# A fused recurrent layer on eight cores: the output stage in eight blocks of 256 columns instead of four of 512

### Which function is being tuned?

```python
# x: (8, 2048, 2048); HID = 5632
xn = layernorm(x)
# attention branch
Xn2 = layernorm(xn) * gamma + beta
Q, K, V = split(Xn2 @ W_in + b_in)
K, V = rotary(K), rotary(V)                    # first 1024 columns
A = 0.5 * sum_over_tokens(cos_sim(K) * cos_sim(V)) + 0.5
s = (A[:, None, :] * Q) @ W_out + b_out + xn
# feed-forward branch, weights are int32 with zero point 128
h = silu(qlinear(xn, wq_gate, s_gate)) * qlinear(xn, wq_up, s_up)
g = silu(qlinear(h, wq_down, s_down))
out = x + s * g
```

### Which lines change?

The output stage goes over 8 blocks of 256 columns. Down weights and output weights get two buffers each, of half the width and the same total size. The down weights of a block come in one transfer instead of four, with one subtraction and one spill. Each matmul writes 256 columns, and the evacuations and the x and output transfers are 256 columns wide. qtg keeps one buffer and is loaded for each group of each block.

```diff
-    wdB = F2.al("wdB", [128, NHT, 512], BF16)
-    woB = F2.al("woB", [128, NKT, 512], BF16)
+    wdB = [F2.al("wdB0", [128, NHT, 256], BF16),
+           F2.al("wdB1", [128, NHT, 256], BF16)]
+    woB = [F2.al("woB0", [128, NKT, 256], BF16),
+           F2.al("woB1", [128, NKT, 256], BF16)]
...
-        for j in range(4):
-            wd_seg_evt = [None] * 4
-            for s, (base, parts) in enumerate(SEGS):
-                w0 = [wd_seg_cons[s], wd_seg_spill[s]]
-                if j == 0:
-                    w0 = w0 + f1_done
-                if h == 0:
-                    ld = dma("gpsimd", wdB[:, base:base + 11, :],
-                             wd4[j, :, base:base + 11, :],
-                             wdlS[s], waits=w0)
...
-            wo_evt = dma("gpsimd", woB, wo4[j], woS,
-                         waits=f1_done + [wo_cons[0]])
+        for jc in range(8):
+            slt = jc % 2
+            w0 = [wd_cons[slt], wd_spill[slt]]
+            if jc < 2:
+                w0 = w0 + f1_done
+            if h == 0:
+                ld = dma("gpsimd", wdB[slt], wd4[jc], wdlS[slt], waits=w0)
+                sub = oneng("vector",
+                            lambda e, slt=slt: e.tensor_scalar(
+                                wdB[slt].rearrange("p k c -> p (k c)"),
+                                wdB[slt].rearrange("p k c -> p (k c)"),
+                                -128.0, None, ALU.add),
+                            sem=semV, waits=[ld])
+                wd_spill[slt] = dma("sync", wds4[jc], wdB[slt], swdS[slt],
+                                    waits=[sub])
+                wd_evt = sub
+            else:
+                wd_evt = dma("sync", wdB[slt], wds4[jc], wdl2S[slt], waits=w0)
+                wd_spill[slt] = None
+            wo_evt = dma("gpsimd", woB[slt], wo4[jc], woS[slt],
+                         waits=([wo_cons[slt]] + (f1_done if jc < 2 else [])))
...
-                    for s, (base, _) in enumerate(SEGS):
-                        ev = mm_group(psD,
-                                      [(hT[:, k, il * 128:(il + 1) * 128],
-                                        wdB[:, k, :], None)
-                                       for k in range(base, base + 11)],
-                                      waits=[wd_seg_evt[s]],
-                                      start=(s == 0), stop=(s == 3))
-                        wd_seg_cons[s] = ev
+                    ev = mm_group(psD,
+                                  [(hT[:, k, il * 128:(il + 1) * 128],
+                                    wdB[slt][:, k, :], psD[:, 0:256])
+                                   for k in range(NHT)],
+                                  waits=[wd_evt])
+                    wd_cons[slt] = ev
```

More of the change, by code:

```diff
@@ L53, in build_program @@
     b_in = nc.dram_tensor("b_in", [3 * D], F32, kind="ExternalInput").ap()
-    wo4 = nc.dram_tensor("wo4", [4, 128, NKT, 512], F32, kind="ExternalInput").ap()
+    wo4 = nc.dram_tensor("wo4", [8, 128, NKT, 256], F32, kind="ExternalInput").ap()
     b_out = nc.dram_tensor("b_out", [D], F32, kind="ExternalInput").ap()
@@ L59, in build_program @@
     wu4 = nc.dram_tensor("wu4", [NHT, 128, NKT, 128], I32, kind="ExternalInput").ap()
-    wd4 = nc.dram_tensor("wd4", [4, 128, NHT, 512], I32, kind="ExternalInput").ap()
+    wd4 = nc.dram_tensor("wd4", [8, 128, NHT, 256], I32, kind="ExternalInput").ap()
     s_g = nc.dram_tensor("s_g", [HID], F32, kind="ExternalInput").ap()
@@ L73, in build_program @@
     wus4 = nc.dram_tensor("wus4", [NHT, 128, NKT, 128], BF16, kind="Internal").ap()
-    wds4 = nc.dram_tensor("wds4", [4, 128, NHT, 512], BF16, kind="Internal").ap()
+    wds4 = nc.dram_tensor("wds4", [8, 128, NHT, 256], BF16, kind="Internal").ap()
     a_scr = nc.dram_tensor("a_scr", [1, D], F32, kind="Internal").ap()
@@ L183, in build_program @@
     swgS = [Sem(nc, "swg0"), Sem(nc, "swg1")]
-    wdlS = [Sem(nc, f"wdl{s}") for s in range(4)]
-    wdl2S = [Sem(nc, f"wdm{s}") for s in range(4)]
+    wdlS = [Sem(nc, f"wdl{s}") for s in range(2)]
+    wdl2S = [Sem(nc, f"wdm{s}") for s in range(2)]
     swdS = [Sem(nc, f"swd{s}") for s in range(4)]
-    woS = Sem(nc, "woS")
+    woS = [Sem(nc, "woS0"), Sem(nc, "woS1")]
     qtlS = Sem(nc, "qtlS")
@@ L707, in f1 @@
             wf_cons[sl] = lastg
-    wd_seg_cons = [None] * 4
-    wd_seg_spill = [None] * 4
-    wo_cons = [None]
+    wd_cons = [None, None]
+    wd_spill = [None, None]
+    wo_cons = [None, None]
     qt_cons = [None]
@@ L715, in build_program @@
     cmb_free = [None]
-    SEGS = [(11 * s, [(11 * s, 4), (11 * s + 4, 4), (11 * s + 8, 3)])
-            for s in range(4)]
     def f2c(h):
@@ L790, in f2c @@
+                    wd_cons[slt] = ev
                     last_bank = mm_group(psY,
                                          [(qtg[:, k, i4 * 128:(i4 + 1) * 128],
-                                           woB[:, k, :], None)
+                                           woB[slt][:, k, :], psY[:, 0:256])
                                           for k in range(NKT)],
                                          waits=[aq_evt, wo_evt])
-                    x_evt = dma("sync", x_ij[sl],
+                    wo_cons[slt] = last_bank
@@ L796, in f2c @@
+                    x_evt = dma("sync", x_ij[sl][:, 0:256],
                                 x_in[gi * 128:(gi + 1) * 128,
-                                     j * 512:(j + 1) * 512],
+                                     jc * 256:(jc + 1) * 256],
                                 xijS[sl], waits=[xij_free[sl]])
-                    bsw = [bs_loaded] if (h == 0 and j == 0 and il == 0) else []
+                    bsw = [bs_loaded] if (h == 0 and jc == 0 and il == 0) else []
                     vv = evac("vector", psD,
-                              lambda e, psD=psD, j=j: e.tensor_tensor(
-                                  ffnstg, psD,
-                                  s_dB[:, j * 512:(j + 1) * 512], ALU.mult),
+                              lambda e, psD=psD, jc=jc: e.tensor_tensor(
+                                  ffnstg[:, 0:256], psD[:, 0:256],
+                                  s_dB[:, jc * 256:(jc + 1) * 256], ALU.mult),
@@ L804, in f2c @@
                               semV, waits=bsw + [gs_free[0]])
                     sS = oneng("scalar",
-                               lambda e: e.activation(gstg, ffnstg, AF.Silu),
+                               lambda e: e.activation(gstg[:, 0:256],
+                                                      ffnstg[:, 0:256],
+                                                      AF.Silu),
                                sem=semS, waits=[vv, cmb_free[0]])
@@ L810, in f2c @@
                                 lambda e, sl=sl, gi=gi: e.activation(
-                                    xnstg, x_ij[sl], AF.Identity,
+                                    xnstg[:, 0:256], x_ij[sl][:, 0:256],
+                                    AF.Identity,
                                     scale=rstdA[:, gi:gi + 1],
@@ L814, in f2c, with comb @@
                                 sem=semS, waits=[x_evt, cmb_free[0]])
[L816 to L823, removed]
+                    def comb(e, psY=psY, sl=sl, jc=jc):
+                        vg(e, e.tensor_tensor(
+                            s1stg[:, 0:256], xnstg[:, 0:256],
+                            b_outB[:, jc * 256:(jc + 1) * 256], ALU.add))
+                        vg(e, e.tensor_tensor(s1stg[:, 0:256], s1stg[:, 0:256],
+                                              psY[:, 0:256], ALU.add))
+                        vg(e, e.tensor_tensor(s1stg[:, 0:256], s1stg[:, 0:256],
+                                              gstg[:, 0:256], ALU.mult))
+                        return e.tensor_tensor(ostg[sl][:, 0:256],
+                                               s1stg[:, 0:256],
+                                               x_ij[sl][:, 0:256], ALU.add)
                     vv2 = evac("vector", psY, comb, semV, waits=[sS, sS2])
@@ L828, in f2c @@
                                 out[gi * 128:(gi + 1) * 128,
-                                    j * 512:(j + 1) * 512],
-                                ostg[sl], outS[sl], waits=[vv2])
+                                    jc * 256:(jc + 1) * 256],
+                                ostg[sl][:, 0:256], outS[sl], waits=[vv2])
                     bank_free[id(psY)] = odone
                 qt_cons[0] = last_bank
-            wo_cons[0] = last_bank
     for h in range(2):
@@ L902 @@
         wv4=C(W_in[:, 2 * D:].reshape(16, 128, 4, 512).transpose(2, 1, 0, 3)),
-        wo4=C(W_out.reshape(16, 128, 4, 512).transpose(2, 1, 0, 3)),
+        wo4=C(W_out.reshape(16, 128, 8, 256).transpose(2, 1, 0, 3)),
         wg4=C(Wg.reshape(44, 128, 16, 128).transpose(0, 3, 2, 1)),
         wu4=C(Wu.reshape(44, 128, 16, 128).transpose(0, 3, 2, 1)),
-        wd4=C(Wd.reshape(4, 512, 44, 128).transpose(0, 3, 2, 1)),
+        wd4=C(Wd.reshape(8, 256, 44, 128).transpose(0, 3, 2, 1)),
```

### What does the profiler show before the change?

The page is one execution under the profiler, slowest core; times in us unless marked ns, Lnnn a source line. Parts: engine busy times, 40 slices in busy tenths (PEclk is TensorE's granted clock), DMA queues, the critical chain, the costliest instruction groups (busy, mean ns, idle before and its releaser), DMA issues.

```text
span 4205.1 us, 37758 instructions; the slowest of 8 cores (4113.1 to 4205.1 us)
## 1 busy us (share of the span) xinstructions
PE 3086.8 (73%) x13120; PEld 1347.6 (32%) x13120; DVE 1109.9 (26%) x1975; ACT 456.5 (11%) x802; POOL 118.1 (3%) x181
## 2 busy tenths in 40 slices
PE   1586694676795888888856574846999998766878
PEld 1232242332232333333322231312444443322323
DVE  3304644205631222222212222222222221222222
ACT  1311123211120000000000000000110000000000
POOL 0100000000000000000000000000000000000000
PEclk8698896798997888888877787968999999888777
DMA  3363312373205445445554627263222223244131
GB/s 79 92 124 70 71 28 80 89 132 79 62 1 148 103 101 109 111 100 108 113 119 124 132 84 165 69 152 108 71 81 71 81 77 97 91 125 130 56 120 48
DMA packets 171770, 399.03 MB, mean 95 GB/s; under 512 B 35777, under 2 KB 101441, under 8 KB 159809
## 3 DMA queue, kind: packets, MB, share of 16 engines
q0 software_dynamic: 23184, 136.36, 20.5%
q1 hardware_dynamic: 148402, 260.25, 18.0%
HBM read 430.14 MB, written 102.77 MB: 127 GB/s over the span
## 4 chain that ended last, share of the span: by engine, by line
PE 59%; DVE 14%; DMA 13%; SPq 6%; issue 4%; ACT 2%; DVEq 1%; another core or an unknown queue 0%; POOL 0%; ACTq 0%; POOLq 0%
PE psX L269 58%; SPq L221 5%; DMA wdB<-wd 4%; DMA qtg<-qts 3%; DMA qts<-qtstg 3%; DVE qtg L770 2%; DMA ropsB<-rops 1%; DMA x_t<-x 1%; PE psT L289 1%; DVE bnst L349 1%; ACT xn2T L439 1%; DVE upstg L696 1%; DVE hT L700 1%; DVE wuB L669 1%; DVE wgB L666 1%
## 5 line engine op out<-in xcount | busy, mean ns | idle before, releaser
L269 PE MATMUL psX<-xnT,wgB 128*128 128x512 bf16 x2816 | 732.7, 420 | 214.5 <-DVE wuB L669 189.8
L269 PE MATMUL psX<-wdB,hT 128*128 128x512 bf16 x2816 | 682.1, 406 | 209.9 <-DVE wdB L734 125.9
L269 PE MATMUL psX<-xnT,wuB 128*128 128x512 bf16 x2816 | 636.5, 379 | 0.0
L269 PEld LDWEIGHTS psX<-xnT,wgB 128*128 128x128 bf16 x2816 | 295.7, 106 | 630.2 <-issue 362.7
L269 PEld LDWEIGHTS psX<-wdB,hT 128*128 128x128 bf16 x2816 | 288.5, 103 | 593.5 <-issue 359.8
L269 PE MATMUL psX<-woB,qtg 128*128 128x512 bf16 x1024 | 270.7, 425 | 254.6 <-DVE qtg L770 254.6
L696 DVE TENSOR_SCALAR upstg<-psX,suP 128x512 f32<-128x512 f32 x176 | 132.1, 751 | 1153.3 <-PE psX L269 1153.3
L269 PEld LDWEIGHTS psX<-xnT,wuB 128*128 128x128 bf16 x2816 | 275.6, 98 | 332.2
L269 PE MATMUL psX<-kvbK,xn2T 128*128 128x512 bf16 x1024 | 267.6, 421 | 147.4 <-DVE krst L527 109.2
L692 ACT ACTIVATE sigstg<-psX,sgP 128x512 f32<-128x512 f32 x176 | 120.9, 687 | 1421.2 <-PE psX L269 1421.2
L269 PE MATMUL psX<-kvbV,xn2T 128*128 128x512 bf16 x1024 | 231.4, 379 | 27.5 <-DVE vrst L557 22.8
(11 more groups left out here) (71 smaller groups left out, 1231.2 us busy)
## 6 DMA issues: line engine op xcount, KB each, us to landing
qtg<-qts SPq DMA_DIRECT2D x64, 512.0 KB, 8.1
wgB<-wg POOLq DMA_DIRECT2D x44, 512.0 KB, 5.4
wuB<-wu POOLq DMA_DIRECT2D x44, 512.0 KB, 9.1
wgs<-wgB SPq DMA_DIRECT2D x44, 512.0 KB, 8.2
wus<-wuB SPq DMA_DIRECT2D x44, 512.0 KB, 9.0
wdB<-wd POOLq DMA_DIRECT2D x16, 1408.0 KB, 27.6
wds<-wdB SPq DMA_DIRECT2D x16, 1408.0 KB, 28.8
wgB<-wgs SPq DMA_DIRECT2D x44, 512.0 KB, 3.8
```

The costliest lines, as they stand in the source:

```text
L269: ins = e.matmul(o if o is not None else ps, l, r, start=(start and i == 0), stop=(stop and i == n - 1))
```

### How long did it take before?

| | |
|---|---|
| time, two runs | 4169.1 and 4557.0 us, median 4363.0 us |
| profiled execution | 4206.6 us; span of its slowest core 4205.1 us |
| TensorE matmul busy | 3086.8 us (73%), 13120 matmuls |
| VectorE busy | 1109.9 us (26%) |
| ScalarE busy | 456.5 us (11%) |
| GpSimd busy | 118.1 us (3%) |
| mean granted TensorE clock, by core | 0.843 to 0.867 |
| matmuls of the down product | 2816, 682.1 us busy |
| matmuls of the output product | 1024, 270.7 us busy |

### What was predicted before the run?

The prediction took the gaps between TensorE's matmul blocks in the output stage, with qtg reloaded whole, as the cost. Its terms summed to +245 us on a profiled 4206.6 and fastest 4169.1 us; it forecast 4410 us, 4290 to 4560.

### Did it help?

The kernel now needs 8.2% more time.

The changed kernel is slower: the ratio of its time to that of the kernel before, taken side by side, is 1.082, with a 95% interval of 1.078 to 1.087. It took 4516 to 4540 us, against 4169 to 4196 us before. Executions of either kernel in which a die ran at a lower clock were slower; they lift the medians of all runs to 4712 and 4292 us, and are left out of the times and ratios here. The profiled execution took 4531.3 us.

A forecast was written before the change was run, and what follows sets the result against it.

The forecast's parts named there:

- column switches of the first half: Output stage, first half, column block changes: 38 to 50 us each, eight against four of 79, say +15 us.
- slow restarts: TensorE in the output stage: restarting slowly after 16 more idle stretches adds about 20 us.
- A group switch: Output stage, only the token group changes: about 19 us, eight instead of four per half, +140 us together.
- A column switch of the second half: Output stage, second half, column block changes: no prefetch, 31 us, eight against four of 44, +70 us.
- The weight load runs ahead there: First half's column switches: the load runs ahead, but subtraction, 2.8 MB spill and qtg load still come in turn.
- Less dense work gives back some clock: Whole kernel: less dense work should give back some clock; no size given.
- Narrow matmuls as such cost nothing: Output stage blocks: matmul columns stay the same with 256 columns, blocks shrink to about 22 us, twice as many.
- If every gap shrank to about 20 us: Output stage gaps: early load and yielding queue save 300 us, about 4050 us; chance 0.03 for faster by over 2%.

### Why was the prediction right in direction and too small?

The main cause of the measured outcome is that the change doubles the number of times that qtg, the scaled Q tile, is reloaded, from 8 to 16 in each half of the output stage, with TensorE idle each time. Half the column width halves the work between two reloads and not the reload: about 9 us of issue and landing and 7.26 us of scaling, behind the combination of the last tile. When the changed kernel reloaded qtg only for every other column block, the loss fell from 8.2% to 2.65%. When the kernel before reloaded qtg twice as often, with all else as it was, the time rose by 5.2% (219 us). The idle time of TensorE for qtg went from 254.6 to 534.3 us. Narrow matmuls alone cost 0.56%.

The prediction forecast 4410 us; the runs took 4516 to 4540 us. The step that failed is its term for the column switches of the first half (the gaps where the column block changes), put at +15 us: they added 83 us. A smaller miss is the term for slow restarts.

Step by step, on core 7 of both kernels:

- *A group switch (the gap where only the group of 512 tokens changes) costs about 19 us, and eight more per half make 140 us together.* Right. The gaps measured 19.3 to 20.6 us, and the sum rose by 152 us.
- *A column switch of the second half costs 31 us instead of 44, since the weight load stands behind the last output in the sync queue: +70 us.* Right. It measured 28 to 30 us, the start of the half 33, and the sum rose by 72 us. The second buffer prefetches nothing there, as the queue works in program order. The issue of the qtg loads, put at 11 us, took 10.3.
- *A column switch of the first half costs 38 to 50 us, eight against four of 79: +15 us.* This is the term that was mis-sized; the sum rose by 83 us. The eight gaps were taken as alike, at about 41 us. The first of them is the start of the stage, where nothing has been prefetched and the loads of two weight blocks run beside that of qtg: it took 73 us, 32 more than counted. Six switches took 44 to 49 us, inside the stated 38 to 50 but 31 us together above the 41 counted. The last took 29, 12 less. The remaining 17 us lie in the kernel before: the 79 us had been read from a piece of the chain that ends before the last output product (180 matmuls, not 196). From product to product the three switches took 75 to 76 us on the slowest core, where the 79 was read, and 69 to 75 on core 7; the start took 84 and 83.
- *The weight load runs ahead there.* It does, but it was counted as help only. It is issued just before the qtg loads and delays them. A switch measured 42 to 51 us with spill and weight load ahead of or beside the qtg loads, 34 to 42 with the spill moved behind them, 29 with the spill alone, and 20 with neither. Holding the weight load back until qtg was scaled brought the switches to 29 to 33 us and the start to 46 to 50 but saved only 10 us of the first half, since the load then delayed the x tiles, output stores and group switches instead.
- *Slow restarts after 16 more idle stretches add about 20 us.* Too small. The blocks of matmuls grew by 51 us: about 10 us for the doubled number of matmuls, at 2.5 ns each, which leaves some 41 us for the restarts. After the idle stretches the granted clock is 0.50, which is 1.2 GHz, and the first 16 output matmuls take up to 3.57 us instead of the 1.91 us that they take at 2.4 GHz; part of the next down product is slow as well. The Trainium skill, TensorE: Matmul & The Clock Gate, section What's actually happening, names the same two states. Two windows of core 7 of the changed kernel show them (granted clock is the third number from the end):

```profile
3871.60:3875.00 3.40, 3.36 (x16) 2.34 (x17) 0.21 (x1) 1.02 (x2) 0.00 (x0) 0.50 0.03 5
3882.00:3893.00 11.00, 11.00 (x103) 9.88 (x101) 3.82 (x9) 1.96 (x4) 0.00 (x0) 1.00 0.08 27
```

- *Less dense work gives back some clock.* It did not. The mean granted clock of the cores was 0.835 to 0.843, against 0.843 to 0.867 before. In the kernel before the dense stretches of core 7 were at the full clock already, so there was nothing to give back, and the idle stretches, which grew, are at the low level. A dense stretch of the kernel before, core 7, then an idle one of the changed kernel, core 7:

```profile
3660.00:3680.00 20.00, 20.00 (x94) 9.10 (x93) 4.08 (x7) 1.44 (x2) 0.00 (x0) 1.00 0.20 53
```

```profile
3906.00:3912.00 6.00, 0.00 (x0) 0.00 (x0) 2.83 (x9) 0.00 (x0) 0.00 (x0) 0.50 0.25 80
```

- *Narrow matmuls as such cost nothing.* This was assumed and holds nearly: split alone in the kernel before, they gave a ratio of 1.0056.
- *If every gap shrank to about 20 us, 300 us would be saved and the time be about 4050 us.* This rival's price does not come out of its own figures: the gaps of the kernel before add up to 168 + 316 + 176 = 660 us, and 32 gaps of 20 us are 640, so the saving would be 20 us before restarts.

The prediction's terms add up to +245 us, and 4410 us is about that sum on the fastest run of the kernel before. On core 7 the two halves grew by 358 us. The missing 113 us are the first half's column switches (68), the blocks (31), the group switches (12) and the second half's column switches (2). As a mean of the cores the span rose by 330 us (4175.9 to 4505.9). How the remaining 2.65% after halving the reloads splits between weights awaited whole, restarts, narrow transfers and DMA collisions was read from one trace and not isolated.

### What carries over to other kernels?

Before halving a tile to double-buffer its weights, count what is reloaded once per tile of the other operand: each such reload stays whole and becomes twice as frequent, and the work that covers it is halved. Count the start of a stage, where nothing is prefetched, apart from the later switches. Then look at where the prefetch is issued in its queue, and at what it flies beside: here a column switch took 42 to 51 us with a 2.8 MB spill ahead of the awaited transfers and the next weight load beside them, 29 with the spill alone and 20 with neither. No run gave qtg a second buffer or changed the order of the loops, so what that would save is open.

### What did the runs show that was not expected?

- Four qtg loads of 512 KB took 2.0 us to issue at a group switch, 6.7 us behind the 2.8 MB spill, 16.5 us beside the weight load of the other queue, and 22.8 us with both. With the weight load held back they took 7.5 us. So a transfer of another queue held back even the issue of these loads.
- Holding the large load back moved its cost and did not remove it: switches shorter by about 15 us, the stage shorter by only 10 us out of 914.
- Doubling the matmuls at the same number of columns cost 2.5 ns for each added one at the full clock (13.10 against 12.95 us for the same columns), although each has a weight load of its own.
